# Moving GpSimd's sums of ternary w2 tiles against VectorE's sums of w1

## The edit

In `tsums`, the first sum waits only for the first tile of the pair, and for pairs 16 to 30 the third and fourth sums wait until VectorE has finished the `w1_sums` of the same group (`v_s` counts these).

```diff
                     b = w_buf(p)
                     q = lambda i: stg[b][:, i * H:i * H + H]
+                    g.wait_ge(v_q, q_of[(2, 2 * p)] + 1)
+                    g.tensor_tensor(q(4), q(1), q(0), op=ALU.subtract, saturate=False).then_inc(g_t, 1)
                     g.wait_ge(v_q, q_of[(2, 2 * p + 1)] + 1)
-                    g.tensor_tensor(q(4), q(1), q(0), op=ALU.subtract, saturate=False).then_inc(g_t, 1)
                     g.wait_ge(g_t, 4 * p + 1)
                     g.tensor_tensor(q(5), q(3), q(4), op=ALU.subtract, saturate=False).then_inc(g_t, 1)
+                    if 16 <= p < NG - 1:
+                        g.wait_ge(v_s, 2 * p - 28)
                     g.wait_ge(g_t, 4 * p + 2)
                     g.tensor_tensor(q(6), q(2), q(5), op=ALU.subtract, saturate=False).then_inc(g_t, 1)
                     g.tensor_tensor(q(1), q(3), q(1), op=ALU.subtract, saturate=False).then_inc(g_t, 1)
```

## The computation

```python
x = layernorm(x + attention(x, Wq, Wk, Wv, Wo))       # x: 8 x 2048 x 2048
scale = mean(abs(w)); w_q = sign(w) * (abs(w) >= 0.7 * scale)   # for w1 and w2
h = gelu(einsum('bsd,fd->bsf', x, w1_q) + b1)          # 8192 features
out = einsum('bsf,df->bsd', h, w2_q) + b2
x = layernorm(x + out)
```

## Where the time went without the edit

| what | value |
|---|---|
| time, median of 2 runs | 3007.63 us (3006.0 to 3009.26) |
| the profiled execution, and its span on the slowest core | 3034.02 us, 3032.5 us |
| busy share: TensorE, VectorE, ScalarE, GpSimd | 94%, 48%, 19%, 17% |
| VectorE busy from 1330 to 2110 us (the groups of w1) | 738.16 of 780 us |
| TensorE's granted clock in that stretch | 0.96 of full speed |
| TensorE's idle time ended by `w1_sums` (L791), whole span | 66.7 us |
| two groups in a row, by starts of L773 (1698.80 and 1753.78 us) | 55.0 us |
| one w2 store, issue to landing, median in that stretch | 6.2 us (5.3 to 8.0) |

### Its profile

The page is one execution under the profiler, slowest core; times in us unless marked ns, Lnnn a source line. Parts: engine busy times, 40 slices in busy tenths (PEclk is TensorE's granted clock), DMA queues, the critical chain, the costliest instruction groups (busy, mean ns, idle before and its releaser), DMA issues.

```text
span 3032.5 us, 33490 instructions; the slowest of 8 cores (2987.8 to 3032.5 us)
## 1 busy us (share of the span) xinstructions
PE 2861.2 (94%) x13114; PEld 1299.7 (43%) x13304; DVE 1451.6 (48%) x1603; ACT 570.7 (19%) x570; POOL 519.5 (17%) x317
## 2 busy tenths in 40 slices
PE   6999999999999779998899898998999999999998
PEld 2444444444444334443344343443434444444443
DVE  1222123322226675669999999999960101301004
ACT  0342023443230002222221122212210000100002
POOL 1000000000004561310212112112122240021410
PEclk9889999999999989999999999999999999999999
DMA  9777347679797878964666666666668454664533
GB/s 171 238 250 197 47 104 200 182 236 236 184 246 203 182 220 224 254 195 135 198 206 193 201 201 203 202 186 213 199 208 300 157 202 159 226 246 144 215 143 137
DMA packets 143675, 594.83 MB, mean 196 GB/s; under 512 B 10656, under 2 KB 68256, under 8 KB 88224
## 3 DMA queue, kind: packets, MB, share of 16 engines
q1 hardware_dynamic: 58464, 420.67, 42.5%
q0 software_dynamic: 23952, 96.51, 15.9%
q10 hardware_dynamic: 61104, 75.50, 7.9%
HBM read 521.37 MB, written 121.64 MB: 212 GB/s over the span
## 4 chain that ended last, share of the span: by engine, by line
PE 67%; DMA 14%; DVE 8%; DVEq 5%; ACT 2%; POOL 2%; issue 2%; SPq 0%; ACTq 0%; POOLq 0%
PE ps L642 26%; PE ps L593 18%; PE ps L494 8%; PE ps L513 7%; DMA sb<-w_t 7%; PE ps L581 4%; PE ps L463 4%; DVEq L775 3%; DMA qs<-w_t 2%; ACT sb L1026 2%; DMA xa<-x_tm 2%; DMA w_c<-stg 1%; DVE stg L776 1%; DMA thr_h<-wacc 1%; DVE pqs L787 1%
## 5 line engine op out<-in xcount | busy, mean ns | idle before, releaser
L642 PE MATMUL ps<-wb,ha 128*128 128x512 fp8e4 x3584 | 773.7, 379 | 0.0
L642 PEld LDWEIGHTS ps<-wb,ha 128*128 128x128 bf16 x3584 | 350.7, 98 | 422.9
L593 PE MATMUL ps<-x,pq 128*128 128x512 bf16 x1003 | 262.1, 417 | 74.5 <-DVE pq L791 66.7
L1026 ACT ACTIVATE sb<-sb 128x2048 f32<-128x2048 f32 x128 | 244.0, 1907 | 304.9 <-DMA sb<-w_t 304.9
L581 PE MATMUL ps<-mm,xf 128*128 128x512 bf16 x1000 | 225.0, 383 | 26.3 <-DVE mm L799 16.4
L593 PE MATMUL ps<-xt,pq 128*128 128x512 bf16 x1005 | 234.7, 384 | 7.2 <-DVE uc L917 6.1
L555 PE MATMUL ps<-bm,wr 128*128 128x512 bf16 x1004 | 224.2, 383 | 17.0 <-DVE mm L799 15.8
L593 PE MATMUL ps<-xt,pqs 128*128 128x512 bf16 x1002 | 230.0, 379 | 1.6 <-ACT x L1045 0.5
L494 PE MATMUL ps<-wr,gg 128*128 128x512 bf16 x1003 | 227.9, 389 | 1.3
L513 PE MATMUL ps<-tt,wr 128*128 128x512 bf16 x1004 | 220.1, 379 | 1.1
L525 PE MATMUL ps<-wr,pp 128*128 128x512 bf16 x1003 | 220.1, 379 | 1.1
(11 more groups left out here) (114 smaller groups left out, 2487.4 us busy)
## 6 DMA issues: line engine op xcount, KB each, us to landing
sb<-w_t SPq DMA_DIRECT2D x128, 1024.0 KB, 6.8
qs<-w_t SPq DMA_DIRECT2D x128, 1024.0 KB, 6.2
wb<-w_c SPq DMA_DIRECT2D x56, 1024.0 KB, 4.9
ha<-h_c SPq DMA_DIRECT2D x56, 1024.0 KB, 7.6
h_c<-hst ACTq DMA_DIRECT2D x32, 1024.0 KB, 9.0
w_c<-stg POOLq DMA_DIRECT2D x32, 896.0 KB, 7.2
h_c<-hss ACTq DMA_DIRECT2D x32, 768.0 KB, 10.6
xz<-x_tm SPq DMA_DIRECT2D x16, 1024.0 KB, 8.4
```

The lines of the kernel that those rows point to most:

```text
L593: m = t.matmul(bank(h_bank[name] + c), w1_op(g, name, k), x2_op(name, k, c), start=(k == 0), stop=(k == 7))
L642: mmi = t.matmul(bank(2 * i + c), ha[m % 5][:, k * 512 + i * P:k * 512 + i * P + P], wb[m % 5][:, k * H + c * 512:k * H + c * 512 + 512], ...
L1026: a.activation(sb[i % 2][:], sb[i % 2][:], AF.Abs, accum_out=sacc[:, i:i + 1]).then_inc(a_st, 1)
```

## Expected

VectorE was taken to bound the groups of w1; a pair would fall from 55.0 to 51.5 us, up to 4.7 less with TensorE's clock spared. Fifteen pairs give 50 to 70 us: 2953 us, range 2928 to 2988.

## Timing with the edit

The edit saved 1.5% of the run time.

The changed kernel takes 0.9851 of the time of the kernel before, 95% interval 0.9816 to 0.9885: faster, by 44.8 us of 3007.63 (3007.63 x 0.0149), which is within 2%. The plain medians are 2987.69 us (11 runs) and 3010.44 us (10 runs); they hold executions in which the cores of one die ran at a lower clock, and the ratio leaves those out. The profiled execution took 2954.82 us.

A forecast was written before the change was run, and what follows sets the result against it.

The forecast's parts named there:

- the outcome "within 2%": Whole kernel: time changes by no more than 2% either way; chance 0.55.
- VectorE limits the groups and the overlap costs 4.15 us a pair: Groups of w1: two take 55.0 us against 48.4 of matmuls; GpSimd's sums stretch VectorE's w1 sums by about 4.15 us.
- a pair loses 6.4 us on the path: Groups of w1: TensorE waits 3.99 us, then its first product takes 6.09 instead of 3.62; fifteen pairs lose 96 us.
- the last two sums would catch the next threshold of a w1 tile for about 1.8 us: Behind w1_sums: GpSimd's last sum meets VectorE's next threshold, 3.05 us instead of 1.28, so about 1.8 us comes back.
- the reads of PSUM in front of it would not be slowed: Groups of w1: VectorE's PSUM reads do not slow beside GpSimd's sums; two evictions (2.4 us) cover the third sum.
- 51.5 us for a pair with VectorE gapless, 3.5 less: Groups of w1: VectorE without gaps needs 2 x 24.85 + 1.8 = 51.5 us for a pair, 3.5 less.
- The better branch, 4.7 less: Groups of w1: if shorter waits also spare TensorE its slow clock, a pair takes up to 4.7 us less.
- Fifteen pairs bring 50 to 70 us: Groups of w1: the saving over all fifteen pairs is 50 to 70 us.
- the strongest danger in each pair: Store of a w2 pair, issued 5 us later, stalls VectorE several us at the next w2 tile; time 3025 us.
- the earlier first sum is off the path outside the groups: At the mm stage: the earlier first sums are off the path.

## Looking back

### Why the prediction was right, and which terms were off

The main cause: in the groups of w1 VectorE has almost no idle time, and GpSimd's sums stretched its w1 sums by 4.15 us in every pair of groups (0.68, 0.69 and 0.69 us became 1.54, 2.34 and 2.33). The change takes all of that away and brings 1.8 us back at another VectorE instruction, the threshold (`tensor_scalar`) of the next w1 tile. With that and a wait of 0.92 us for TensorE that fell away too, a pair went from 54.50 to 51.10 us, and the groups from 881.9 to 828.2 us. With only the last two sums moved the kernel took 0.9879 of the time before (0.9855 to 0.9904), with the whole change 0.9851 (0.9816 to 0.9885); with those two sums left out altogether, a pair took 49.30 us.

The forecast was 2953 us, 54.6 below; the ratio gives 44.8 below, or 2962.8 us, inside the range of 2928 to 2988 and in the outcome "within 2%" that had the largest chance. By its steps:

- That VectorE limits the groups and the overlap costs 4.15 us a pair: right. After the change the three stretched w1 sums take 0.68, 0.69 and 0.69 us in the trace.
- That a pair loses 6.4 us on the path, from TensorE's wait of 3.99 us and its slower first product: too much. With GpSimd's last two sums left out no VectorE instruction is stretched, and a pair is 5.2 us shorter (54.50 to 49.30); of TensorE's loss only VectorE's wait of 0.92 us was part of the pair's time. The forecast did not use the 6.4.
- That the last two sums would catch the next threshold of a w1 tile for about 1.8 us: right; it takes 3.08 us instead of 1.28. That the reads of PSUM in front of it would not be slowed: right, 1.22 and 1.21 us beside a sum.
- 51.5 us for a pair with VectorE gapless, 3.5 less: measured 51.10, and 3.40 less. The sum counts two groups at 24.85 us, 49.70 together, a term that no row shows; without any stretch the pair took 49.30. The better branch, 4.7 less if TensorE is spared its slow clock, did not come: TensorE was spared (its first product takes 3.61 instead of 6.09 us), but that is worth VectorE's 0.92 us, which the 3.40 hold already.
- Fifteen pairs bring 50 to 70 us: 53.7 us in the groups, so right for the stage, and too much for the kernel. The term that was left out is the join, from the last product of `x2` itself with `w1` to the first matmul of the second product, which grew from 11.2 to 21.1 us. The prediction had the mechanism, a store that lands too late for the next w2 tile, and held it for the strongest danger in each pair. In the middle pairs it did not happen: no wait for a store is on record for VectorE from 1440 to 2100 us; in one of them the store went out at 1728.11 us and the buffer was written again only at 1739.82. It happened once in the groups, in the last one, where no w1 tiles are made between the w1 sums and the next w2 tile: on core 0 VectorE waits 7.34 us for the store instead of 3.20, and over the eight cores 7.34 to 8.91 instead of 1.85 to 3.20.
- That the earlier first sum is off the path outside the groups was said of an earlier stage, and no difference ahead of the groups could be put down to it; in the last group it is on the path, and slows a compare (`scalar_tensor_tensor`) of VectorE from 2.35 to 3.94 us.

The longer join has more than one cause. When the last of the moved pairs was not made to wait for the w1 sums, so that its store went out sooner, the join was 16.2 us, 4.9 shorter, and the groups were 4.0 longer. With GpSimd's first sum back behind both tiles of the pair and the last two moved, the join was 19.5 us, 1.6 shorter, which is what the compare is stretched by. The rest is not settled: with the first sum alone moved, where no store is held back, the join was still 17.1 us against 11.2. It may be that TensorE comes to its last group sooner relative to VectorE, and then waits for it; that was not measured by itself.

The Trainium skill says in "SBUF — State Buffer", section "Who interferes with whom", that a VectorE instruction with two SBUF inputs contends with a GpSimd instruction that reads SBUF, and one with at most one SBUF input outside the two-port modes does not. The traces agree: a w1 sum with two SBUF inputs takes 2.34 us instead of 0.69 beside GpSimd's sums, an addition that reads PSUM and one SBUF tile keeps its 1.22 us. The threshold has one SBUF input and was stretched (3.08 instead of 1.28 us), so by that rule it would run in a two-port mode; no trace names its mode. The same section says that the second to start is blocked until the first is done. That agrees nearly: in the changed kernel GpSimd's last sum ends at 1727.57 us, and the threshold that started beside it at 1725.57 ends at 1728.65, 1.08 us behind the sum, where it takes 1.28 us alone.

### What to carry to other kernels

Where GpSimd works beside a VectorE that is the limit, place its work under those VectorE instructions that the trace shows unslowed beside it (here the reads of PSUM), and add up the stretched times per period: free period, plus stretch, plus waits gave every measured period here to 0.13 us. A stretched instruction counts as busy in the profile, so look at one kind of instruction in two places and not at the busy share. And look at the last turn of a loop by itself: work moved later in each turn is free only while the turn has something else to do before its result is needed.

### What the runs showed of the hardware that was not expected

How long TensorE waits does not by itself tell whether its next product is slow. In the kernel before, between 1440 and 2175 us on the slowest core, every pair has a wait of 3.98 to 4.34 us, and the product behind it took 5.30 to 6.09 us wherever all its 16 matmuls are on record (0.57 of the full clock over one of 6.09). With GpSimd's first sum alone moved the waits are 2.41 to 3.10 us, and one and the same wait goes both ways (TensorE's timeline on that kernel's slowest core, 1440 to 2160 us):

```profile
1522.88 5.19 PE L594 MATMUL ps<-x,pq 128*128 128x512 bf16 x16 [2.42 <-DVE pq L792]
...
1627.18 5.30 PE L594 MATMUL ps<-x,pq 128*128 128x512 bf16 x16 [2.85 <-DVE pq L792]
...
1732.34 3.61 PE L594 MATMUL ps<-x,pq 128*128 128x512 bf16 x16 [2.42 <-DVE pq L792]
...
1889.27 3.61 PE L594 MATMUL ps<-x,pq 128*128 128x512 bf16 x16 [2.85 <-DVE pq L792]
```

The granted clock is 0.69 and 0.67 of full speed over the first two, so partly at the lower level of 1.2 GHz, and 1.00 over the other two. Of 14 such waits 8 were followed by a product of 3.61 us and 6 by a slow one; what decides between them is not shown. VectorE waited for TensorE only behind the six slow ones. So 1.57 us a pair less stretch on VectorE (4.15 to 2.58) also spared TensorE a part of its slow products, and the groups gained 35.8 us where 25 had been expected from VectorE's instructions alone.
